# The first stage's edge one-hots made by GpSimd in 18 small compares, not by VectorE in one large

### Which function is being tuned?

```python
x = _layernorm(x + _L0_gnn_ref(x, edge_index, edge_attr_128, ...))   # the stage of the change
x = _layernorm(x + _L1_gnn_ref(x, L1_gnn_W, src, dst))               # three propagations
x = _layernorm(x + _L2_gnn_ref(x, ..., edge_index))                  # attention over edges
x = _layernorm(x + _L3_gnn_ref(x, edge_index, edge_attr_128, ...))

def _L0_gnn_ref(x, edge_index, edge_attr, W1, b1, gamma, beta, prelu_a, W2, b2):
    summed = segment_sum(edge_attr, edge_index[1], n)       # by one-hot matmuls
    agg = summed / max(cnt, 1)
    h = concatenate([x, agg], 1) @ W1 + b1
    h = prelu(layernorm(h) * gamma + beta)
    return h @ W2 + b2
```

### What was edited?

GpSimd makes the one-hots ahead of its first stores: for each block it waits until the block's buffer is free, then does 18 compares of 128x128, each with one column of `dloc` as the scalar of its partition. Each adds one to `s_oh0`, so TensorE waits for 18 times the count. VectorE's compare and its wait for `s_edge` are gone; its other instructions keep their order.

```diff
@@ GpSimd
             def usual_case():
+                pool.wait_ge(s_dloc, 1)
+                pool.wait_ge(s_rep, 3)
+                for w in range(NW):
+                    pool.wait_ge(s_edge, w + 1)
+                    for k in range(K):
+                        nc.gpsimd.tensor_scalar(oh[:, w % 2, k, :], iota_f[:, :], dloc[:, w, k:k + 1], None, ALU.is_equal).then_inc(s_oh0, 1)
                 store_rows(0, kv_tab)
@@ VectorE
-            def onehot(w, numbers):
-                return V.tensor_tensor(
-                    oh[:, w.mod(2), :, :], at_window(dloc, w).unsqueeze(2).to_broadcast([P, K, P]),
-                    numbers.unsqueeze(1).to_broadcast([P, K, P]), ALU.is_equal)
...
                 batch(comb_onehots, 1)
-                if w is not None:
-                    dve.wait_ge(s_edge, w.v + 1)
-                    onehot(w, iota_f[:, :]).then_inc(s_oh0, 1)
                 step(ends)
@@ TensorE
                     if w is not None and b == WB // 2:
-                        pe.wait_ge(s_oh0, w.v + 1)
+                        pe.wait_ge(s_oh0, (w.v + 1) * K)
                         pe.wait_ge(s_ea[w.mod(2)], (w.div(2) + 1) * 16)
                         l0_features(w, 0, KM)
```

### What does the profiler show before the change?

The page is one execution under the profiler, slowest core; times in us unless marked ns, Lnnn a source line. Parts: engine busy times, 40 slices in busy tenths (PEclk is TensorE's granted clock), DMA queues, the critical chain, the costliest instruction groups (busy, mean ns, idle before and its releaser), DMA issues.

```text
span 2983.7 us, 53656 instructions
## 1 busy us (share of the span) xinstructions
PE 2466.1 (83%) x19142; PEld 1967.4 (66%) x19142; DVE 1945.7 (65%) x3852; ACT 1021.2 (34%) x1659; POOL 975.9 (33%) x1006
## 2 busy tenths in 40 slices
PE   7786777777779999999999975677777778777887
PEld 6675666666668888888777754555555555555554
DVE  8896999999963333332444445677777777777775
ACT  0004666666650000000111113445444444544444
POOL 1381000000000000000000017777777777777750
PEclk9999999999999999999999986799999999999998
DMA  3116555555568888888666644566666666666654
GB/s 83 9 23 154 222 224 223 215 216 214 215 238 300 300 299 292 301 300 301 234 240 246 234 163 130 163 199 197 207 202 201 194 203 205 200 200 209 200 180 120
DMA packets 215063, 615.69 MB, mean 206 GB/s; under 512 B 56445, under 2 KB 147287, under 8 KB 183601
## 3 DMA queue, kind: packets, MB, share of 16 engines
q1 hardware_dynamic: 161424, 432.82, 42.6%
q0 software_dynamic: 46480, 123.70, 13.6%
q10 hardware_dynamic: 7056, 57.81, 5.5%
HBM read 525.69 MB, written 89.38 MB: 206 GB/s over the span
## 4 chain that ended last, share of the span: by engine, by line
PE 51%; ACT 19%; DVE 13%; issue 8%; ACTq 3%; POOL 3%; DMA 3%; DVEq 1%; SPq 0%; POOLq 0%
PE acc L1654 23%; PE pair L1688 7%; ACT r_l L804 6%; DVE sc L1216 4%; PE acc L1606 4%; ACT r_zq L748 4%; PE pair L1705 3%; PE psA L1544 3%; ACT r_l L806 3%; POOL r_rows L672 3%; DVE r_rows L1214 2%; ACTq L731 2%; PE pair L1626 1%; PE psA L1677 1%; PE pair L1724 1%
## 5 line engine op out<-in xcount | busy, mean ns | idle before, releaser
L672 POOL DMA_INDIRECT r_rows<-kv_tab,idx_cur x882 | 835.4, 947 | 274.4 <-issue 272.6
L1654 PE MATMUL acc<-r_zq,r_rows 128*128 128x256 f16 x7203 | 820.3, 273 | 7.0 <-DVE r_zq L1042 3.7
L1654 PEld LDWEIGHTS acc<-r_zq,r_rows 128*128 128x128 bf16 x7203 | 711.1, 99 | 104.7 <-issue 10.8
L658 POOL DMA_DIRECT2D kv_tab<-store x49 | 26.5, 542 | 1508.8 <-DVE store L1164 1445.4
L1688 PE MATMUL pair<-r_zq,r_l 128*128 128x128 f32 x1764 | 239.7, 291 | 158.8 <-DVE r_rows L1214 88.2
L1705 PE MATMUL pair<-r_oh,r_w 128*128 128x512 bf16 (+1 forms) x1716 | 363.6, 367 | 0.0
L748 ACT CAST r_zq<-pair 128x784 bf16<-128x784 f32 x392 | 305.6, 836 | 165.3 <-PE pair L1626 164.7
L1688 PEld LDWEIGHTS pair<-r_zq,r_l 128*128 128x128 f32 x1764 | 216.9, 198 | 192.2 <-DVE r_rows L1214 108.3
L1762 PE MATMUL acc<-r_rows,r_oh 128*128 128x136 f32 x1764 | 227.3, 290 | 87.2 <-DVE r_rows L1228 87.2
L1762 PEld LDWEIGHTS acc<-r_rows,r_oh 128*128 128x128 f32 x1764 | 218.9, 198 | 108.7 <-issue 108.7
L1626 PE MATMUL pair<-r_rows 128*128 128x196 bf16 x1568 | 188.8, 252 | 105.8 <-ACT r_zq L748 62.6
(11 more groups left out here) (222 smaller groups left out, 3136.9 us busy)
## 6 DMA issues: line engine op xcount, KB each, us to landing
r_rows<-adj SPq DMA_DIRECT2D x147, 1568.0 KB, 7.1
adj<-r_zq SPq DMA_DIRECT2D x49, 1568.0 KB, 5.3
r_oh<-adj SPq DMA_DIRECT2D x132, 512.0 KB, 4.4
r_rows<-in_edge_attr ACTq DMA_DIRECT2D x49, 1152.0 KB, 5.7
r_tab<-drow_tab SPq DMA_DIRECT2D x49, 576.0 KB, 4.3
r_rows<-kv_tab,idx_cur POOLq DMA_INDIRECT x882, 3.1
r_rows<-adj SPq DMA_DIRECT2D x12, 640.0 KB, 4.7
kv_tab<-store POOLq DMA_DIRECT2D x49, 128.0 KB, 6.1
```

Source lines behind the costliest of these rows:

```text
L672: pool.indirect_dma_start(rows[:, w.mod(2), k * D2:(k + 1) * D2], None, kv_tab, bass.IndirectOffsetOnAxis(ap=idx_cur[:, w.mod(2), k:k + 1] ...
L1654: m = mm(acc[:, G.mod(2), 0:width], aslot[:, G.mod(3), s, :], z[:, s, :], start=(s == 0), stop=(s == NW - 1))
```

### How long did it take before?

| | before |
|---|---|
| median of 3 runs | 2981.99 us |
| profiled execution | 2985.34 us, span 2983.7 us |
| TensorE matmul busy | 2466.1 us (83%) |
| VectorE busy | 1945.7 us (65%), 3852 instructions |
| ScalarE busy | 1021.2 us (34%) |
| GpSimd busy | 975.9 us (33%), 1006 instructions |
| 240 to 872 us of the span: VectorE, TensorE, ScalarE, GpSimd | 560.54, 492.77, 425.84, 0.00 us busy |

### What did the forecast say?

The prediction took VectorE to bound the first stage: 2.55 us per block saved, 1.8 us lost, leaving 0.75 x 49 = 37 us faster, so 2945 us, range 2880 to 3030.

### What happened to the run time?

New time over old: 1.0331, so slower.

The kernel after took 3080.19 us (median of 4, 3079.74 to 3080.53) against 2981.52 us before: ratio 1.0331, 95% interval 1.0313 to 1.0349, 98.7 us slower. The change costs 3.3%, and the whole predicted range, 2880 to 3030 us, lies under it.

What follows compares the result with a forecast made beforehand.

Steps and rivals of the forecast that it cites:

- VectorE sets the pace in the first stage, so 2.55 us taken off it are worth up to 125 us: First stage: VectorE, busy 91.85 us in 100, paces; removing its 2.55 us compare from 49 blocks saves up to 125 us.
- The wait of 1.28 us for ScalarE's eviction: TensorE's wait in each first-stage block, where some of the gain was expected to be lost.
- 18 x 0.3 = 5.4 us on GpSimd, well inside a block: GpSimd's 18 compares per first-stage block, estimated at 0.3 us each from a 0.293 us select: 5.4 us.
- The two engines may disturb each other: First stage: some ten of 18 GpSimd operations each hold one VectorE instruction back about 0.2 us, giving back 2 us.
- 1.8 us per block: Loss taken in all from the 2.55 us saved in each first-stage block, leaving 0.75 us.
- the slow case of 3034 us: GpSimd and VectorE fully exclude each other: 13.8 us per block, 52 us more; slower overall was given 0.32.
- Two one-hot buffers let GpSimd run ahead: First stage: the two one-hot buffers let GpSimd make its compares ahead, with 5.4 us of work per block.

### Why was the prediction wrong?

The main cause of the 98.7 us: GpSimd needs 14.71 us for the 18 compares of a block (828 of them in 676.64 us, without a pause), where a block took 12.74 us before, and TensorE must wait for them; (14.71 - 12.74) x 46 = 91 us, and the first edge matmul starts 5 us later. It is the wait for GpSimd's results, and not time that the other engines lose beside it: with VectorE making the one-hots as before and GpSimd the same compares for nobody, the kernel took 2984.95 us against 2984.14, and with nine one-hots of a block made by each engine 2985.21 us.

- **"VectorE sets the pace in the first stage, so 2.55 us taken off it are worth up to 125 us": wrong.** It was read from the busy share, 92 us in 100. The chain of waits of the same stretch has no VectorE in it: 12.74 us go round between ScalarE's evictions and copies and TensorE's matmuls. Halving VectorE's edge compare changed nothing (2985.21 us), and neither did leaving out nearly all of VectorE's block one-hots, which cut its load to 35 us in 100: the block took 12.76 us (the kernel 2990.92 us, of which 6.8 us lie ahead of the stage). Halving ScalarE's evictions, with half of the edge compare off VectorE, did: block 11.84 us, kernel 2947.54 us. So there was nothing to win, however cheap GpSimd had been. The wait of 1.28 us for ScalarE's eviction, which the prediction took for a place where some of the gain may be lost, belongs to the loop that sets the pace.
- **"18 x 0.3 = 5.4 us on GpSimd, well inside a block": wrong, and together with the next step this sets the sign.** The 0.3 came from a select of the same size at 0.293 us. Undisturbed, the compare took 0.58 us (18 in 10.43 us, every other engine waiting): about 0.25 us per instruction and 2.6 ns per column. Alone that would still have fitted, at 10.4 us per block.
- **"The two engines may disturb each other": they do, but the other way round.** I let GpSimd hold VectorE back, 1.8 us per block, and the slow case of 3034 us had both exclude each other. Measured, VectorE's block compares grew by 0.025 and 0.055 us, which for four of each is 0.3 us per block, while GpSimd's rose from 0.60 us beside an idle VectorE to 1.06 us beside a busy one, 0.83 on the mean; with VectorE's block compares all but removed they fell to 0.610 us. This stretching of GpSimd's compares is the step from 10.4 us, under the block time of 12.74, to 14.7, over it.
- **"Two one-hot buffers let GpSimd run ahead": true only if it is faster than the block.** In the kernel after it waited for a buffer once, for 0.68 us; with 9 compares per block it waited 4.37 us in each block.

The Trainium skill's page "SBUF — State Buffer" (section "SBUF: two separate sides") states that GpSimd and a VectorE instruction with two SBUF inputs take a shared port pair as an exclusive lock: whoever starts first holds it for the whole instruction while the other fully blocks. On GpSimd's side the trace agrees that it is held back (0.60 us against 1.06). On VectorE's side it does not agree, and the measurement decides: with GpSimd computing through the whole stage, VectorE's compares took 0.970 us in place of 0.961, 0.735 in place of 0.683, 2.638 in place of 2.550.

### What carries over to other kernels?

The busiest engine need not be the one that sets the time: ask the chain of waits of that stage which engine stands in it, before pricing work taken off any other. Work moved to an idle engine must be cheaper per round than the round itself, priced with the neighbours running; here 10.4 us alone became 14.7 us beside VectorE, across a block time of 12.74. Where part of the work keeps the receiver under that line (9 of 18 compares here, 8.41 us of a block) the move cost nothing, 2985.21 us against 2984.14, and gained nothing either, as another loop set the pace.

### What did the hardware show beyond that?

- GpSimd's compare splits into about 0.25 us per instruction and 2.6 ns per column, so 2304 columns in one instruction took 6.11 us and in 18 of 128 took 10.43. The Trainium skill's page "GPSIMD Engine Reference" (section "3.1 Elementwise — side-by-side cycle accounting") states about 1.8 cycles at 1.2 GHz per element for its best loop, an estimate of 1.5 ns; with 2.6 ns per column this compare is slower than that.
- The contention of the two engines was one-sided: VectorE lost 0.009 to 0.088 us on its compares, while GpSimd's compare of 0.58 us grew with VectorE's load. In 300 to 850 us it took 0.610 us with VectorE busy 191 us of the 550 (nearly all of its block one-hots left out), 0.834 with 358 (the kernel after), 0.946 with 458 (nine one-hots on each engine) and 1.177 with 516 (the compares for nobody). An instruction moved to GpSimd should be timed there beside VectorE's real load.
- TensorE's granted clock fell where it waited for GpSimd: 0.93 of full speed on the mean of 700 to 800 us, against 1.00 before. Behind one wait of 2.60 us, 22 records of edge matmuls took 5.02 us at 0.52, nearly all of it the lower level of 1.2 GHz; in the block before, without such a wait, they took 2.64 us at 1.00. It costs nothing here, since GpSimd's compares alone fill the chain.
